# Softmax normalisation and output projection moved within an attention kernel

**Profile.** One profiled execution on the slowest core, in us unless ns is written; L12 is line 12 of the kernel. 1 busy time (PEld: TensorE's weight loads), 2 busy tenths in 40 slices (PEclk: granted clock), 3 DMA queues, 4 the chain that ended last, 5 costly groups with the idle time before them and its releaser, 6 DMA issues.

```text
span 748.1 us, 17541 instructions
## 1 busy us (share of the span) xinstructions
PE 659.2 (88%) x7385; PEld 329.2 (44%) x7385; DVE 545.0 (73%) x904; ACT 434.9 (58%) x582; POOL 121.6 (16%) x115
## 2 busy tenths in 40 slices
PE   2479999989999999899999999899999988784697
PEld 1256633334545454454545545454554424221243
DVE  6886166736767787778767787678778787784778
ACT  4672211128676867778676787778677766593000
POOL 3675000001020200102020010102000000033300
PEclk9999999999999999999999999999999999897699
DMA  8921311310102011110201111110101121355195
GB/s 313 265 86 45 98 44 57 116 72 8 53 24 68 14 49 42 43 46 31 68 9 53 36 49 46 31 54 24 53 35 36 46 78 41 74 122 142 34 360 207
DMA packets 46901, 57.43 MB, mean 77 GB/s; under 512 B 17504, under 2 KB 24360, under 8 KB 46568
## 3 DMA queue, kind: packets, MB, share of 16 engines
q1 hardware_dynamic: 44520, 52.12, 22.2%
q10 hardware_dynamic: 2304, 4.20, 1.5%
HBM read 29.09 MB, written 9.11 MB: 51 GB/s over the span
## 4 chain that ended last, share of the span: by engine, by line
PE 60%; DVE 16%; DMA 9%; SPq 5%; issue 4%; ACT 4%; POOL 2%; ACTq 0%
PE accp L785 14%; PE fillp L686 9%; PE fillp L724 9%; PE stp L761 7%; DVE tops L1268 7%; PE stp L844 6%; PE fillp L701 5%; DMA sc<-inv_d 4%; DMA bqk<-b_qk 2%; SPq L442 2%; PE stp L847 2%; PE fillp L735 2%; PE stp L769 2%; PE stp L824 1%; POOL qks L1444 1%
## 5 line engine op out<-in xcount | busy, mean ns | idle before, releaser
L1268 DVE TENSOR_REDUCE tops<-fillp 128x4 f32<-128x512 f32 x576 | 371.9, 686 | 150.6 <-PE fillp L724 106.1
L1074 ACT ACTIVATE probs<-stp,exp_scale 128x1024 f32<-128x1024 f32 (+3 forms) x384 | 328.4, 899 | 67.1 <-PE stp L769 47.4
L785 PE MATMUL accp<-probs,va 128*32 128x512 f32 (+3 forms) x1536 | 166.9, 507 | 5.5 <-DVE raw L1304 5.5
L761 PE MATMUL stp<-qks 53*128 53x512 f16 (+3 forms) x768 | 129.9, 334 | 17.7 <-ACT probs L1074 16.9
L724 PE MATMUL fillp<-qks 51*128 51x512 f16 (+3 forms) x832 | 121.1, 317 | 9.4 <-DVE tops L1268 7.5
L686 PE MATMUL fillp<-xs,wqks 128*128 128x256 f16 (+1 forms) x696 | 99.7, 296 | 5.3 <-POOL wqks L1452 5.3
L761 PEld LDWEIGHTS stp<-qks 53*128 53x128 f16 x768 | 37.9, 93 | 111.9 <-ACT probs L1074 60.8
L686 PEld LDWEIGHTS fillp<-xs,wqks 128*128 128x128 f16 x696 | 65.9, 101 | 31.9 <-issue 12.4
L724 PEld LDWEIGHTS fillp<-qks 51*128 51x128 f16 x832 | 42.4, 94 | 76.2 <-DVE tops L1268 63.1
L769 PE MATMUL stp<-maskb,identb 64*128 64x64 bf16 (+1 forms) x1024 | 64.8, 203 | 0.0
L1433 POOL CAST pieces<-qk 128x512 f16<-128x512 f32 x32 | 19.5, 610 | 242.3 <-ACT qk L978 242.3
(11 more groups left out here) (140 smaller groups left out, 491.5 us busy)
## 6 DMA issues: line engine op xcount, KB each, us to landing
qks<-pieces SPq DMA_DIRECT2D x192, 64.0 KB
probs<-in_L_attn_hidden_states SPq DMA_DIRECT2D x5, 1024.0 KB, 13.2
g_d<-probs ACTq DMA_DIRECT2D x16, 256.0 KB, 2.0
att<-raw SPq DMA_DIRECT2D x32, 128.0 KB
sc<-inv_d SPq DMA_DIRECT2D x8, 512.0 KB
out<-probs SPq DMA_DIRECT2D x12, 256.0 KB, 3.5
att<-w_qk SPq DMA_DIRECT2D x1, 2048.0 KB, 12.3
wqk<-w_qk SPq DMA_DIRECT2D x8, 256.0 KB, 2.9
```

What stands on the lines that cost most here:

```text
L761: m = pe.matmul(stp[pairs.n % 2][:, j, 0:w], k_of(u, j, ROWS_ALL, pair, kb * P, (kb + 1) * P), q_of(u, j, ROWS_ALL, pair, (c + 1) * CH - w ...
L785: m = pe.matmul(accp[VC * h:VC * (h + 1), CH - w:CH], va[b][:, kb, g * HG + h, :], probs[(exps.n // 2 - 1) % 3][:, h, 0:w], start=(kb == 0 ...
L1074: act.activation(buf[:, 2 * pair:2 * pair + 2, 0:w], stp[i % 2][:, :, 0:w], ACT.Exp, scale=exp_scale[:, 0:1]).then_inc(s_exp, 1)
L1268: dve.tensor_reduce(tops[:, at:at + CT], bank[:, :].rearrange("p (s n) -> p s n", n=P), AX.X, ALU.max)\
```

**Old kernel.**

| what | value |
|---|---|
| time, median of 3 runs (lowest to highest) | 746.27 us (744.56 to 747.19) |
| profiled execution's own time | 749.86 us |
| its span | 748.1 us |
| mean granted TensorE clock | 0.965 |
| busy: TensorE matmul / VectorE / ScalarE / GpSimd | 659.2 / 545.0 / 434.9 / 121.6 us |
| last product of probabilities and values ends | about 680.2 us into the span |

**Task.**

```python
# x: (2, 1024, 512) f32
xn = layernorm(x)
qkv = xn @ w_attn + b_attn                       # 32 heads of 16
q, k, v = heads(split(qkv))
scores = einsum('bqhd,bkhd->bhqk', q, k) / 16
scores = where(causal, scores + slopes * (kpos - qpos), -inf)
out = einsum('bhqk,bkhd->bqhd', softmax(scores), v)
s = out.reshape(2, 1024, 512) @ w_proj + b_proj
g = silu(xn @ kernel + bias + lora_terms(xn))    # adapters chosen by gate, and a shared one
result = x + s * g
```

**Patch.** The normalisation is cut into nine parts: one for each trip and batch (1024 tokens), the last of them in two halves of 512. Seven are done in the even step that follows; GpSimd adds the value bias and splits them in two pieces. The bias of the projection is folded into x (x + g * bias) ahead of time, on GpSimd for batch 0 and on VectorE for batch 1. `w_proj` is loaded and its largest value taken in the prologue, and GpSimd splits it in the first step. The tiles of batch 0 are projected through the ring within steps 2 and 3 of the last trip; the tiles of batch 1 have eight banks behind the last step. The weights of the next trip are loaded earlier and split in unit 3.

```diff
-PARTS = [(1, range(DTS - 1)), (0, range(DTS)), (1, range(DTS - 1, DTS))]
-NORMAL_AT = {0: (0, 0), 2: (0, 1), **{CT + n: at for n, at in enumerate([(0, 2), *((1, j) for j in range(DTS))])}}
+PARTS = [(dt, b, 0, CHUNKS) for dt in range(DTS) for b in range(BATCH)][:-1] + [(DTS - 1, BATCH - 1, c, 1) for c in range(CHUNKS)]
+LAST = len(PARTS) - 1
+INVERSE_AT, NORMAL_AT = (CT, 2), (10, 5)
+INVERSE_LAST, NORMAL_LAST = 8, NU - 1
+WP_AT = 12
+EARLY = QT
+PROJ_AT = {(2, 6): [(0, 0), (0, 1), (0, 2)], (2, 7): [(1, 0), (1, 1), (1, 2)], (2, 8): [(2, 0), (2, 1), (2, 2)],
+           (2, 9): [(0, 3), (1, 3)], (2, 10): [(2, 3), (3, 0), (3, 1)], (2, 11): [(3, 2), (3, 3), (4, 0)],
+           (3, 0): [(4, 1), (4, 2), (4, 3)], (3, 1): [(5, 0), (5, 1)], (3, 2): [(5, 2), (5, 3)], (3, 3): [(6, 0), (6, 1)],
+           (3, 4): [(6, 2), (6, 3)], (3, 5): [(7, 0), (7, 1)], (3, 6): [(7, 2), (7, 3)]}
-WEIGHTS_AT = 2
+WEIGHTS_AT = 3
...
+        def add_projection_bias(engine, who, i):
...
+            engine.tensor_tensor(gated[who], gt[i // 4][:, i % 4, :], bfb[:, :], ALU.mult).then_inc(s_gated[who], 1)
+            engine.wait_ge(s_gated[who], nth + 1)
+            engine.tensor_tensor(to, to, gated[who], ALU.add).then_inc(s_xb[who], 1)
...
             def step(trip, u, last):          # transfers
...
+                if p is not None:
+                    sums_in(p)
+                if last and u == 2:
+                    store_inverses(p)
+                    inverses(p)
+                    sp.wait_ge(s_v, vs.n)
+                    load_four(gt, g_d, 1)
...
                 store_raw(trip, u, 0)
+                if p is not None and not (last and u == 2):
+                    store_inverses(p)
+                    inverses(p)
...
+                if last and u == 3:
+                    sums_in(LAST - 1)
+                    store_inverses(LAST - 1)
+                    inverses(LAST - 1)
+                    outputs(0, 4)
+                early_loads(trip + (u + 1) // STEPS, (u + 1) % STEPS)
+                store_raw(trip, u, 1)
...
+            sums_in(LAST)
+            store_inverses(LAST)
+            inverses(LAST)
+            outputs(4, NT)
...
+            def proj_late(half, parts):       # TensorE, behind the last step
+                for i in range(EARLY + half * CT, EARLY + (half + 1) * CT):
...
+                    for k in parts:
+                        m = proj_part(i, late[i - EARLY], k)
...
+            for half in range(2):
+                proj_late(half, range(KT - 1))
+                pe.wait_ge(s_endhi, half + 1)
+                pe.wait_ge(s_endlo, half + 1)
+                proj_late(half, [KT - 1])
...
+                    if j == 1 and i == WP_AT:     # VectorE, prologue
+                        dve.wait_ge(s_wp, 16)
+                        largest_to(0, wp.rearrange("p k o -> p (k o)"))
...
+                    p = part_before(trip, u)      # VectorE, each unit
+                    if p is not None and n == INVERSE_AT[last and u == 2]:
+                        inverse(p)
+                    if p is not None and n == NORMAL_AT[last and u == 2]:
+                        normalise(p)
+                    if last and u == 3 and n == INVERSE_LAST:
+                        inverse(LAST - 1)
+                    if last:
+                        for i, k in PROJ_AT.get((u, n), ()):
+                            if k == KT - 1:
+                                proj_out(i)
+                    if last and u == 3 and CT <= n < NU - 1:
+                        add_bias(1, EARLY + n - CT)
+                    if last and u == 3 and n == NORMAL_LAST:
+                        normalise(LAST - 1)
...
+            def normalise(p):
...
+                dve.wait_ge(s_invb, 16 * (p + 1))
+                to = invb[b][:, part]
+                dve.scalar_tensor_tensor(out=to, in0=att[:, dt, b * SEQ + part.start:b * SEQ + part.stop],
+                                         scalar=scale[:, 4:5], in1=to, op0=ALU.mult, op1=ALU.mult).then_inc(s_am, 1)
...
+            def proj_out(i):
...
+                dve.scalar_tensor_tensor(out=y, in0=bank[:, :], scalar=back_proj[:, 0:1], in1=y,
+                                         op0=ALU.mult, op1=ALU.mult).then_inc(s_y, 1)
+                dve.wait_ge(s_y, i + 1)
+                dve.tensor_tensor(to, y, to, ALU.add).then_inc(s_res, 1)
...
+            last_piece(LAST - 1)
+            add_bias(1, NT - 1)
+            inverse(LAST)
+            normalise(LAST)
+            last_piece(LAST)
+            for i in range(EARLY, NT):
+                proj_out(i)
...
+            def pieces_of_part(p):            # GpSimd
...
+                pool.tensor_scalar(t, t, bvs[:, dt:dt + 1], None, ALU.add).then_inc(s_as, 1)
...
+                pool.tensor_copy(hi, by_chunk).then_inc(s_athi, 1)
...
+                pool.tensor_tensor(lo, by_chunk, hi, ALU.subtract).then_inc(s_atlo, 1)
```

More of the change, by code:

```diff
@@ L294, in attention_and_gate @@
         s_invst = sem("s_invst")
-        s_invb = [sem(f"s_invb{p}") for p in range(len(PARTS))]
+        s_invb = sem("s_invb")
         s_am = sem("s_am")
@@ L298, in attention_and_gate @@
         s_athi = sem("s_athi")
-        s_lasthi = sem("s_lasthi")
         s_atlo = sem("s_atlo")
-        s_last = sem("s_last")
+        s_endhi = sem("s_endhi")
+        s_endlo = sem("s_endlo")
+        s_bound = sem("s_bound")
+        s_wps = sem("s_wps")
+        s_wphi = sem("s_wphi")
         s_wpp = sem("s_wpp")
@@ L307, in attention_and_gate @@
         s_y = sem("s_y")
-        s_yg = sem("s_yg")
+        s_gated = [sem(f"s_gated{i}") for i in range(2)]
+        s_xb = [sem(f"s_xb{i}") for i in range(2)]
         s_res = sem("s_res")
@@ L347, in attention_and_gate @@
         g_t = [probs[1 + i // 4][:, i % 4, :] for i in range(8)]
[L349 to L363, removed]
+        invb = [f32view(sc[0])[:, b * SEQ:(b + 1) * SEQ] for b in range(BATCH)]
+        wp = f32view(sc[1]).rearrange("p (k o) -> p k o", k=KT)
+        wpp = [sc[2][:, 2 * a:2 * a + 2, :].rearrange("p a n -> p (a n)").rearrange("p (k o) -> p k o", k=KT)
+               for a in range(HALVES)]
+        atp = att[:, :, :].bitcast(F16).rearrange("p k (b c a n) -> p k b c a n", b=BATCH, c=CHUNKS, a=HALVES)
+        xs_t = xs[:, :, :, :].rearrange("p a k n -> p (a k n)").bitcast(F32).rearrange("p (i t d) -> p i t d", i=4, t=4)
+        fours = [f32view(t).rearrange("p (t d) -> p t d", t=4) for t in (sc[3], sc[1], step_tiles[0], step_tiles[1])]
+        xt = [fours[0], fours[2], xs_t[:, 1], xs_t[:, 3]]
+        gt = [fours[1], xs_t[:, 0], xs_t[:, 2], fours[3]]
+        gated = [t[:, :, :].rearrange("p k n -> p (k n)") for t in (wqk[1], wv)]
+        sums = [sums_t[:, p % 2, 0:32 * part[3]] for p, part in enumerate(PARTS)]
+        inv = [inv_t[:, p % 2, 0:32 * part[3]] for p, part in enumerate(PARTS)]
         block = ctx.enter_context(nc.Block())
@@ L369, in dt_of, with part_before, pieces_at @@
             return trip + ahead // STEPS
+        def part_before(trip, u):
+            return 2 * trip + u // 2 - 1 if u % 2 == 0 and (trip or u) else None
+        def pieces_at(p):
+            dt, b, c, chunks = PARTS[p]
+            t = invb[b][:, c * CH:(c + chunks) * CH].rearrange("p (c n) -> p c n", n=CH)
+            return t, atp[:, dt, b, c:c + chunks, 0, :], atp[:, dt, b, c:c + chunks, 1, :], bvs[:, dt:dt + 1]
+        def add_projection_bias(engine, who, i):
+            nth = i % EARLY
+            if nth == 0:
+                engine.wait_ge(s_bp, 16)
+            if nth % 4 == 0:
+                engine.wait_ge(s_xg[i // 4], 32)
+            to = xt[i // 4][:, i % 4, :]
+            if nth:
+                engine.wait_ge(s_xb[who], nth)
+            engine.tensor_tensor(gated[who], gt[i // 4][:, i % 4, :], bfb[:, :], ALU.mult).then_inc(s_gated[who], 1)
+            engine.wait_ge(s_gated[who], nth + 1)
+            engine.tensor_tensor(to, to, gated[who], ALU.add).then_inc(s_xb[who], 1)
         def repeated(a, at, n):
             return bass.AP(tensor=a.tensor, offset=a.offset, ap=[*a.ap[:at], [0, n], *a.ap[at:]])
-        max_banks, misc_banks, scale_banks = [], [], []
+        max_banks, misc_banks, scale_banks, proj_banks, late_banks = [], [], [], [], []
         def row(a):
@@ L493, in _, with sums_in @@
                 sp.sem_inc(s_raw[c], 32)
[L495 to L515, removed]
-            def stretches(t, p):
[L519 to L526, removed]
+            def stretches(t, p):
+                dt, b, c, chunks = PARTS[p]
+                at = b * SEQ + c * CH
+                return t[dt * DT_HEADS:(dt + 1) * DT_HEADS, at:at + chunks * CH]\
+                    .rearrange("h (a n) -> h a n", n=32 * chunks)
+            def sums_in(p):
+                dt, b, c, chunks = PARTS[p]
+                for k in range(c, c + chunks):
+                    sp.wait_ge(s_raw[k], 32 * (1 + STEPS * dt + 2 * (b + 1)))
                 sp.dma_start(sums[p], stretches(sums_d, p)).then_inc(s_sums, 16)
```

(242 more changed lines are left out.)

37 lines of the change are left out of this document (17 added, 20 removed).

**After the run.** The edit saved 3.2% of the run time.

The kernel takes 722.62 us (median of 4 runs, 721.86 to 723.97) against 746.73 us before; the ratio is 0.9678, with a 95% interval from 0.9644 to 0.9712. The profiled execution has a span of 721.1 us, against 748.1.

What follows compares the result with a forecast made beforehand. It saw a 67.9 us tail behind attention in which the arithmetic waits on itself. Attention's end 680, plus 15 of added work and 29 of tail, made 724 us of span; timed runs 2 below: 722 us, range 712 to 734.

Steps and rivals of the forecast that it cites:

- the normalising leaves the end: Behind the last product: one half part and eight two-operation tiles remain, 29 us instead of 67.9.
- the early projection isn't free: Last two steps: batch 0 brings 96 matmuls, 20.6 us, partly into TensorE's idle time; attention ends some 10 us later.
- The step that failed: Ahead of the end: normalising, reciprocals and weight maximum put about 15 us on VectorE; 5 us should reach TensorE.
- The way to a slower kernel that was named: Even steps: VectorE waits for the broadcast, TensorE behind it; 49 us against 5 counted, 766 us; slower had chance 0.04.

**Why the prediction was right, and where its terms missed.**

The total came out within 1 us, 722.62 us against 722, and that is in part luck. The span was forecast as 724 us and measured as 721.1. The time was put 2 us below the span, from a kernel before whose profiled execution lay 3.6 us above the median known then; the median now lies 1.5 us above the span, as each run of the change takes 2.0 us more than its own span. The two misses, 2.9 us and 3.5 us the other way, nearly cancel.

The main cause of the 24.1 us is two changes of about equal worth, and only one of them was in the sum: the normalising taken out of the end, 11.9 us by itself, and the weights of the next trip asked for earlier, 9.6 to 12.8 us. The early projection of batch 0 gave some 3 us, and the place of one load in the prologue took 4.8 back.

**Right: the normalising leaves the end.** The forecast was that 29 us would remain behind the last product of probabilities and values (the tail), instead of 67.9; it was 31.1. With batch 0 projected at the end as before, the tail was 48.8 us: 19.1 of the 36.9 us come from the normalising and 17.7 from the projection that was moved. The broadcast of all inverses (19.51 us), and VectorE's 15 us of normalising behind it, are no longer waited for. The terms held one by one: 7.7 us for the last sums to return as inverses (8.0 counted), 4.32 for the half broadcast (5), 11.2 for eight tiles (11.7; at the 2.11 us that a tile with three operations took before, they would be 16.9, an estimate). What made the tail 2 us longer than the forecast is that the last copy to `raw` came 3.1 us behind the last product, where the sum had nothing. By itself, with batch 0 projected at the end, the weights as before and the prologue's load of `w_proj` behind the small transfers, the normalising took the kernel from 747.6 to 735.7 us: 19.1 us less at the end, and 6.3 more ahead of the last trip's second step (2.0 in the prologue, 4.3 in the steps). That run keeps the bias of the projection folded into x, which saves VectorE an operation a tile; that is some 3 us of it by the same estimate, for the four tiles that stand behind the last matmul there.

**Right in kind, 3 us short: the early projection isn't free.** Its 96 matmuls were priced at 20.6 us, half of them in idle time of TensorE, so the last two steps should grow by 10 us; they grew by 12.8 for 19.4 us more of TensorE's work, so that 6.6 us of it fell into idle time. With batch 0 projected behind the last step instead, the tail grew by 17.7 us, the last two steps shrank by 13.9, and the kernel took 725.7 us: this part of the change is worth about 3 us, where the forecast's prices make 10.

**The step that failed: "Normalising in seven steps, the reciprocals and the maximum of the projection weights put about 15 us on VectorE; a third of it, 5 us, should reach TensorE".** This was the whole account of what lies ahead of the last two steps (a step is 4 heads of one batch), and it gave a loss of 5 us. Measured was a gain of 2.9 us: the prologue lost 6.6, and the steps gained 9.5. The price of the normalising was sized well. In a step that has it, the time between VectorE's two copies is 22.63 us, in one without 21.62, so 1.01 us of its 1.27 us operation reaches the end, six times in the first stretch of steps:

```profile
572.42 0.68 DVE L1397 COPY raw<-accp 128x512 f32<-128x512 f32 x1
...
591.36 1.27 DVE L1482 SCALAR_TENSOR_TENSOR sc<-att,scale,sc 128x1024 f32<-128x1024 f32 x1
...
595.05 0.68 DVE L1397 COPY raw<-accp 128x512 f32<-128x512 f32 x1
```

With 21.62 us between the two copies of a step and 9.92 from there to the next step, the 13 steps and 12 gaps up to the last trip's first step make 400.1 us. The kernel before took 415.1, 15.0 more; the kernel after 406.8, 6.7 more: six times 1.01, and 0.6 in the first step. So the steps paid 6.7 us for the added work, near the 5 forecast, and were freed of 15.0 us of something else.

Two terms were not there at all.

- **The weights of the next trip.** The prediction passed over the line of the diff that loads them earlier. Before, ScalarE waited for them in line, as its timeline in the second step shows, and 14.9 us in all (10.2 for bqk, 4.7 for wv), about the 15.0 above; the exponentials behind it, and TensorE behind those, came later. The line is from the kernel before:

```profile
209.56 0.72 ACT L947 ACTIVATE wqk<-wqk,scale 128x512 f32<-128x512 f32 x1 [2.23 <-DMA bqk<-b_qk]
```

  The chain of waits of the kernel before shows why they were late: the queue issued them (L388) only behind the stores of the step's second copy (L468, L470).

```profile
203.40 0.61 DVE raw L1304
204.03 0.55 SPq L468
204.61 0.57 SPq L470
205.23 0.44 SPq L388
205.71 3.83 DMA bqk<-b_qk
209.56 0.73 ACT wqk L947
```

  On the page before, that transfer holds 2% of the span on the chain; on the page after it is not among the chain's entries. After, every stretch from the closing copy of a step to the next copy takes 9.92 us up to the last trip, where it was 9.9 to 12.2. With loads and scaling put back the kernel took 735.4 us, 12.8 more than the change; with the loads alone put back, 732.2, 9.6 more. So the earlier loads are worth about as much as the normalising.

- **The place of `w_proj` in the queue.** Its 1 MB was asked for ahead of two transfers of 256 KB that the gate's first matmul needs. Those landed 8.0 us after they were asked for, against 3.7 before, TensorE stood 4.36 us, and its granted clock in that stretch (88.4 to 98 us) was 0.64, against 1.00 before. With the load behind them the kernel took 717.8 us, 4.8 less than the change. Of the prologue's 6.6 us, 1.8 remain in that run, near to the 2.3 us that the maximum of the projection weights took.

The Trainium skill, "DMA: Bandwidth & Descriptors", section "Queues, rings and completion order", says that the transfers that SyncE issues share one queue, and that each DMA engine takes its descriptors from it in ring order. The trace agrees: the small transfers landed 8.0 us after their issue behind the large one, and 3.5 with it behind them.

**The way to a slower kernel that was named**, VectorE waiting for each broadcast with TensorE standing still, did not come about in the steps: between the reciprocal in unit 4 and the product in unit 10 there is time enough, and the product costs 1.01 us a step. It did come about once, at the very end, where VectorE waits for the first half's inverses and the last copy comes 3 us behind the last product.

**What to carry to other kernels.**

Ask of each line of a diff which wait in the trace it touches, also of lines that look like housekeeping: moving a load ahead of a wait in the queue's program was worth about as much as the restructuring that the change was about (9.6 to 12.8 us against 11.9). A total that comes out right is no proof of its terms; compare the two traces stretch by stretch at the same events, and set the time of the profiled execution beside the median before an offset is read from it. And work moved into a stretch that is nearly full on the same engine mostly moves the time with it: of 17.7 us that the early projection took from the tail, 13.9 came back.

**What the runs showed of the hardware.**

After the idle 4.36 us the first twelve gate matmuls ran slower: six took 2.72 us, the next six 2.21, where six take 1.45 us in the run without the pause (the granted clock of 0.64 is a mean over a stretch with both levels, 1.2 and 2.4 GHz). So a wait of 4.4 us cost some 2 us more behind it.

VectorE's sum of two SBUF operands of 128x512 took 0.69 us alone, and 0.98 to 1.28 us while GpSimd was adding biases in the second last step; GpSimd's own took 1.27 us, and up to 1.60 at that time:

```profile
654.10 0.75 DVE L1494 SCALAR_TENSOR_TENSOR sc<-fillp,back_proj,sc 128x512 f32<-128x512 f32 x1 [8.56 <-PE fillp L942]
654.89 1.28 DVE L1497 TENSOR_TENSOR sc<-sc 128x512 f32<-128x512 f32 x1
```

```profile
655.70 1.60 POOL L403 TENSOR_TENSOR wqk<-xs,bfb 128x512 f32<-128x512 f32 x1
```

The Trainium skill, "SBUF — State Buffer", section "Who interferes with whom", has it that a VectorE instruction with two SBUF inputs contends with a GpSimd instruction that reads SBUF. These rows agree; VectorE's operation with one operand in PSUM (L1494) kept its 0.74 to 0.75 us in the same stretch.
